# The difference of x1 and its shifted self: from GpSimd, reading SBUF, to VectorE, reading PSUM

## The chip, the cores and the metric

The kernel runs on all 8 cores of one Trainium2 chip, as one launch. The time is that of the slowest core, in device microseconds. A profiled execution gives a trace of each core; the rows below are those of its slowest, core 3. The engines are TensorE (PE in the rows; PEld is its weight load), VectorE (DVE), ScalarE (ACT), GpSimd (POOL) and SyncE (SP), which issues most of the DMAs.

## The reference, cut to what matters

Four blocks follow one another, each with a residual sum and a layer norm. The first layer (a scan, then the block that is changed here) is computed on every core for all 32 sequences of 256 tokens, since the second layer's attention needs statistics over all tokens. The second layer is computed on each core for its own four sequences.

```python
x = _layernorm(x + _L0_attn_ref(x, ...))    # scan over the tokens; its result is x1
# _L0_ffn_ref, with x = x1:
x_prev = jnp.concatenate([jnp.zeros((B, 1, C), x.dtype), x[:, :-1, :]], axis=1)
xr = mu_r * x + (1.0 - mu_r) * x_prev
xk = mu_k * x + (1.0 - mu_k) * x_prev
r = jax.nn.sigmoid(jnp.einsum('btc,dc->btd', xr, W_r))
k = jnp.einsum('btc,dc->btd', xk, W_k)
k_act = jnp.square(jax.nn.relu(k))
out = r * jnp.einsum('btc,dc->btd', k_act, W_v)
x = _layernorm(x + out)                     # x2
x = _layernorm(x + _L1_attn_ref(x, ...))    # needs statistics of x2 over all 8192 tokens
x = _layernorm(x + _L1_ffn_ref(x, ...))     # mixture of experts
```

The kernel forms the mixes as `x_prev + mu * (x - x_prev)`, so each token and channel needs the difference `x - x_prev` once.

## The kernel before, in words

The first layer goes over 16 chunks of 512 tokens (two sequences each). Every engine has its own program, and in each of them `steps` (L243 on) sets the order: for a step s it goes through a list of (when, stage) and emits the stage for chunk s - when. So the order on an engine is fixed; an instruction starts once all before it on its engine have started and its semaphore waits are met. A wait that is not met holds back everything behind it on that engine.

A chunk c passes these stages. PE makes the scan's output and the projection of x (`y`) in bank Y, ACT squares it (`squares`), POOL makes the root (`root1`, one operation of 128x4), ACT writes the normed x1 (`norm1`). In step c+1 PE turns x1 into bank X1 with four transposes, so that channels are partitions (`turn_x1`, L350, transposes on L356), and ACT copies the bank into the SBUF buffer x1T, one column to the right in each sequence (`copy_x1`, L527). Before the change POOL then subtracts x1T's columns 0 to T-1 from its columns 1 to T (`difference`, L786, tile diff). In step c+2 DVE makes xk and xr from diff (`mix`, L663), and PE multiplies xk (`k_pre`, L369). ACT takes its relu (L532); in step c+3 PE multiplies xr (`r_pre`, L375), DVE squares k (`square_k`, L671, tile k_sq), PE multiplies that (`value`, L384) and DVE makes the gate and the residual sum z (L679, L684). In step c+4 DVE takes statistics of z, and in steps c+5 and c+6 root, norm and `gram` (L404) follow.

PE's list for one step s is: `r_pre` of chunk s-3, `y` of s, `value` of s-3, `turn_x1` of s-1, `k_pre` of s-2, `gram` of s-6, `turn_x2` of s-6. DVE's is, beside the scan: `square_k` of s-3, `mix` of s-2, `stats2` of s-4, `gate` and `residual` of s-3.

Bank X1 has a second user. `turn_x2` (L408, transposes on L416) turns the normed x2 of the core's own chunks, 0 and 1 alone, into it; ACT copies them out (`copy_x2`). It is emitted in steps 6 and 7, behind the `turn_x1` of chunks 5 and 6 in the same step. The dict `in_bank` counts how many x1 and x2 have been put into the bank so far:

```python
need(e, x1_copied, in_bank["x1"])      # in turn_x1 and in turn_x2: ACT has copied every x1 put in so far
need(e, x2_copied, in_bank["x2"])
```

In `turn_x1` of chunk c that count is c. In `turn_x2` of chunk 0 it is 6 (the x1 of chunks 0 to 5 were put in), and of chunk 1 it is 7.

In steps 5 and 6 PE also multiplies into a bank that is not used yet (`await_k2`, L92) while it waits for k_sq. These products are not read.

Of the kernel before, what the change touches and what calls it, by code (L numbers as in the profile page):

```python
# [9 lines left out]
ALU = mybir.AluOpType  # L10
# [5 lines left out]
B, T, D = 32, 256, 128  # L16
# [33 lines left out]
def need(eng, sem, n):  # L50

    if n > 0:
        eng.wait_ge(sem, n)
# [98 lines left out]
def first_layer(nc, t, m, bank):  # L152
# [4 lines left out]
    with ExitStack() as ctx:  # L157
# [4 lines left out]
        bv = lambda ap: ap.rearrange("p (b t) -> p b t", b=BC)  # L162
# [31 lines left out]
        x1T = two("x1_ch_sb", (P, BC, T + 1))  # L194
        diff, xr, xk, kr, k2 = (two(n) for n in ("diff", "xr", "xk", "k_relu", "k_sq"))
# [7 lines left out]
        Y, X1, KP, RP, VP, PB, GP = bank[0:2], bank[2], bank[3], bank[4], bank[5], bank[6], bank[7]  # L203
# [16 lines left out]
        y_mm, s_ss, s_ve1, s_rstd1, normed1, x1_turned, x1_copied, s_diff, s_xk, s_xr = (sem(n) for n in (  # L220
            "y_mm", "square_sums_done", "var1_done", "rstd1_done", "normed1", "x1_turned", "x1_copied", "diff_done",
            "xk_done", "xr_done"))
# [11 lines left out]
        def normed(c):  # L234

            return m["tok"][:, c * TT:(c + 1) * TT, :] if c < OCH else x2k[c % 2]
# [6 lines left out]
        def steps(order):  # L243

            for s in range(NCH + DEPTH):
                for when, stage in order:
                    if isinstance(when, tuple) and when[0] == "part":  # L250
                        if s == when[2]:
                            stage(when[1])
                    elif isinstance(when, tuple):
                        u, r = divmod(s + when[1], UCH)
                        if r == 0 and (2 if when[0] == "later" else 1) <= u < NU:
                            stage(u + 1)
                    elif 0 <= s - when < NCH:
                        stage(s - when, (s - when) % 2)
# [35 lines left out]
        def _(e):  # L294
            in_bank = {"x1": 0, "x2": 0}
# [54 lines left out]
            def turn_x1(c, p):  # L350
                e.wait_ge(normed1, TT * (c + 1))
                need(e, x1_copied, in_bank["x1"])
                need(e, x2_copied, in_bank["x2"])
                in_bank["x1"] += 1
                for k in range(TT):
                    last = e.transpose(X1[:, k * P:(k + 1) * P], x1k[c % 3][:, k, :], sq("ident"))  # L356
                last.then_inc(x1_turned, 1)
# [29 lines left out]
            def turn_weights(_):  # L387
                e.wait_ge(s_k2, NCH)
                e.wait_ge(late_ready, 6)
                for b in range(3):  # L390
                    last = e.transpose(KP[:, b * P:(b + 1) * P], m["wrows"][:, b, :], sq("ident"))
                last.then_inc(weights_turned, 1)
# [15 lines left out]
            def turn_x2(c, p):  # L408
                if c >= OCH:
                    return  # L410
                e.wait_ge(n2.normed, TT * (c + 1))
                need(e, x1_copied, in_bank["x1"])
                need(e, x2_copied, in_bank["x2"])
                in_bank["x2"] += 1
                for k in range(TT):
                    last = e.transpose(X1[:, k * P:(k + 1) * P], normed(c)[:, k, 0:D], sq("ident"))  # L416
                last.then_inc(x2_turned, 1)
# [29 lines left out]
            def await_k2(c):  # L447
# [7 lines left out]
                (("part", 1, 19), raw_v), (("part", 2, 1), b_pre), (0, y), (("part", 3, 0), await_x),  # L455
                (("part", 2, 5), await_k2), (("part", 3, 6), await_k2), (3, value),
                (("part", 4, 1), delta_pre), (1, turn_x1), (("part", 0, 21), turn_weights), (2, k_pre), (6, gram),
                (6, turn_x2)
            ])
            e.wait_ge(dn_in, 16)  # L460
# [130 lines left out]
        def _(e):  # L591
# [58 lines left out]
            def h_low(i):  # L650
# [4 lines left out]
                        e.wait_ge(stacked[u - 1][q], 16 * 6)  # L655
                e.tensor_tensor(hl[:, :], h[:, :], hh[:, :].bitcast(F32), ALU.subtract).then_inc(s_hl, 1)

            def mix(c, p):

                e.wait_ge(s_diff, c + 1)  # L660
                for mu, dst, done, used in (("mu_k", xk, s_xk, k_mm), ("mu_r", xr, s_xr, r_mm)):
                    need(e, used, c - 1)
                    e.scalar_tensor_tensor(out=bv(dst[p][:, :]), in0=bv(diff[p][:, :]), scalar=m["cols"][:, COL[mu]:COL[mu] + 1],  # L663
                                           in1=x1T[p][:, :, 0:T], op0=ALU.mult, op1=ALU.add).then_inc(done, 1)
# [49 lines left out]
            for k in range(2):  # L714
# [41 lines left out]
            e.wait_ge(cols_in, 16)  # L756
            steps([
                (("scan", 4), decay_b), (("later", 2), state_early), (("part", 2, 3), h_low), (("part", 0, 5), center_bp),
                (("scan", 5), decay_sums), (3, square_k), (2, mix), (4, stats2), (("later", 3), shifted_early), (("part", 0, 20), center_late),
                (("part", 2, 0), shifted_early), (("later", 2), h_low), (("part", 2, 2), state_early),  # L760
                (("part", 4, 2), soft_sum), (3, gate), (("part", 3, 1), soft_sum),
                (("scan", 3), state_sums), (3, residual)
            ])
            c = NCH - 1
# [8 lines left out]
        @block.gpsimd  # L773
        def _(e):
            def root1(c, p):
                e.wait_ge(s_ss, TT * (c + 1))
                e.tensor_scalar(ve1[p][:, :], ss[p][:, :], 1.0 / D, EPS, ALU.mult, ALU.add).then_inc(s_ve1, 1)  # L777
                e.wait_ge(s_ve1, c + 1)
                need(e, normed1, TT * (c - 1))
                e.tensor_tensor(rstd1[p][:, :], ve1[p][:, :], power[:, :], ALU.pow).then_inc(s_rstd1, 1)  # L780

            def difference(c, p):
                e.wait_ge(x1_copied, c + 1)
                need(e, s_xk, c - 1)
                need(e, s_xr, c - 1)
                e.tensor_tensor(bv(diff[p][:, :]), x1T[p][:, :, 1:T + 1], x1T[p][:, :, 0:T], ALU.subtract).then_inc(s_diff, 1)  # L786

            def root2(c, p):
                n2.root(e, c, p)

            e.memset(hs[3 * HID:STK, :].bitcast(F32), 1.0).then_inc(h_ones_set, 1)
            e.memset(hs[0:3 * HID, 0:P].bitcast(F32), 0.0).then_inc(h_ones_set, 1)
            e.wait_ge(h_ones_set, 2)
            e.memset(power[:, :], -0.5).then_inc(n2.power_set, 1)
            n2.setup(e)
            e.wait_ge(n2.power_set, 4)
            e.wait_ge(early_in, 16)
            e.tensor_tensor(wd_sum[:, :], sq("Wd"), sq("ident"), ALU.add).then_inc(wd_ready, 1)
            e.wait_ge(wd_ready, 2)
            e.tensor_scalar(mean_d[:, :], mean_d[:, :], 1.0 / D, None, ALU.mult).then_inc(wd_ready, 1)  # L800
            e.wait_ge(wd_ready, 3)
            e.tensor_scalar(wd[:, :], wd_sum[:, :], 1.0, mean_d[:, 0:1], ALU.mult, ALU.add).then_inc(wd_ready, 1)
            e.wait_ge(wc4_ready, 1)
            e.tensor_scalar(mean_c4[:, :], mean_c4[:, :], 1.0 / D, None, ALU.mult).then_inc(wc4_ready, 1)
            e.wait_ge(wst_ready, 1)
            e.tensor_scalar(mean_c[:, :], mean_c[:, :], 1.0 / D, None, ALU.mult).then_inc(wst_ready, 1)
            e.wait_ge(wst_ready, 2)
            e.tensor_scalar(wst_raw[:, :], wst_raw[:, :], 1.0, mean_c[:, 0:1], ALU.mult, ALU.add).then_inc(wst_ready, 1)
            e.wait_ge(wc4_ready, 2)
            e.tensor_scalar(wc4[:, :], wc4_raw[:, :], 1.0, mean_c4[:, 0:1], ALU.mult, ALU.add).then_inc(wc4_ready, 1)  # L810
            e.wait_ge(wst_ready, 3)
            e.tensor_copy(wst_hi[:, :], wst_raw[:, :]).then_inc(wst_ready, 1)
            e.wait_ge(wst_ready, 4)
            e.wait_ge(scol_in, 16)
            e.tensor_scalar(wst_part, wst_hi[:, :].bitcast(F32), scol[0:STK, 3:4], None, ALU.mult).then_inc(wst_rest, 1)
            e.wait_ge(wst_rest, 1)
            e.tensor_tensor(wst[:, :], wst_raw[:, :], wst_part, ALU.subtract).then_inc(wst_ready, 1)
            e.tensor_copy(m["identb"][:, :], sq("ident")).then_inc(ident_cast, 1)
            e.wait_ge(edges_set, EDGES)

            def load_select(_):
                e.dma_start(m["sel"][:, :, :], t["select"]).then_inc(sel_in, 16)

            steps([
                (("part", 0, 5), load_select), (6, root2), (1, root1), (2, difference)
            ])
            e.wait_ge(sel_in, 16)

# [697 lines left out]
```

## Time and profile before

| | before |
|---|---|
| median of 3 runs | 211.56 us (211.43 to 212.74) |
| profiled execution: its time, its span on the slowest core | 211.27 us, 209.5 us |
| spans of the 8 cores | 208.2 to 209.5 us |
| mean granted TensorE clock of the cores | 0.992 to 0.998 |
| busy over the span: PE, DVE, ACT, POOL | 195.4, 162.2, 144.0, 115.8 us |

The profiled execution's time has 1.8 us around the span of core 3. The first layer takes about the first 121 us of the span, the second the rest. Busy shares are averages over both; what the change touches lies between 24 and 121 us.

### The profile page before, as it was taken

To read this page: it belongs to the slowest core of one execution; us is meant where nothing else is said; L and a number is where in the kernel's file an instruction comes from. 1 tells how busy PE (TensorE), PEld (TensorE's weight loads), DVE (VectorE), ACT (ScalarE), POOL (GpSimd) and SP (SyncE) were. 2 spreads that over 40 slices of the span, in tenths; PEclk is the share of its full clock that TensorE was granted. 3 is DMA by queue.
4 is the path that set the end of the run, shared out by engine and by line. 5 is a ranking of instruction groups with operands and counts; after the bars stand their busy time and mean duration, and the time that the engine had idled before them with its cause. 6 is when DMAs were issued, how large, how long until landed. Compare 5 with 4: busy or idle time off the path is not lost. (4 is left out here: it accounts for less than half of the span.)

```text
span 209.5 us, 3985 instructions; the slowest of 8 cores (208.2 to 209.5 us)
## 1 busy us (share of the span) xinstructions
PE 195.4 (93%) x1195; PEld 145.2 (69%) x1195; DVE 162.2 (77%) x455; ACT 144.0 (69%) x431; POOL 115.8 (55%) x149
## 2 busy tenths in 40 slices
PE   7789999998999999999999988999999999999980
PEld 6536767876889988999988855778786454554450
DVE  1079769899998999999889955757996645798844
ACT  3157899877979998999986678678997723330200
POOL 7072234789745596876675438836998131231202
PEclk9999999999999999999999999999999999999998
DMA  4999963430140003200000000000000199998101
GB/s 70 282 301 303 268 249 78 84 64 3 39 104 13 2 0 87 68 3 0 0 2 3 2 0 0 5 2 0 0 0 3 25 175 217 215 217 180 40 14 50
DMA packets 9620, 16.58 MB, mean 79 GB/s; under 512 B 1786, under 2 KB 5854, under 8 KB 8958
## 3 DMA queue, kind: packets, MB, share of 16 engines
q1 hardware_dynamic: 9088, 15.80, 29.9%
q0 software_dynamic: 112, 0.39, 1.2%
q8 instruction: 10, 0.16, 0.3%
q10 hardware_dynamic: 398, 0.12, 0.3%
q14 instruction: 12, 0.10, 0.2%
HBM read 13.69 MB, written 0.66 MB: 68 GB/s over the span
## 5 line engine op out<-in xcount | busy, mean ns | idle before, releaser
L1307 POOL TENSOR_TENSOR relu_sq<-relu 128x512 f32<-128x512 f32 x23 | 24.6, 1089 | 23.6 <-ACT relu L1251 23.5
L1251 ACT ACTIVATE relu<-bank 128x512 f32<-128x512 f32 x36 | 20.6, 597 | 15.3 <-PE bank L1148 15.0
L521 ACT ACTIVATE x_tok<-bank,rstd 128x128 f32<-128x128 f32 x64 | 18.2, 366 | 3.2 <-issue 2.7
L134 POOL TENSOR_TENSOR norm_rstd<-norm_var_eps,norm_power 128x4 f32<-128x4 f32 x16 | 19.2, 1200 | 2.0
L777 POOL TENSOR_SCALAR var_eps<-square_sum 128x4 f32<-128x4 f32 x16 | 3.9, 244 | 29.7 <-ACT square_unused L513 29.7
L384 PE MATMUL bank<-squares,k_sq 128*128 128x128 f32 x128 | 17.9, 283 | 1.4 <-DVE k_sq L671 1.2
L786 POOL TENSOR_TENSOR diff<-x_ch_sb 128x512 f32<-128x512 f32 x16 | 18.3, 1141 | 1.2 <-ACT x_ch_sb L527 1.2
L149 ACT ACTIVATE x_tok<-z,norm_rstd 128x128 f32<-128x128 f32 x54 | 17.3, 402 | 1.9 <-POOL norm_rstd L134 1.9
L780 POOL TENSOR_TENSOR rstd<-var_eps,power 128x4 f32<-128x4 f32 x16 | 17.5, 1092 | 1.3
L404 PEld LDWEIGHTS bank<-x_tok 128*128 128x128 f32 x112 | 14.5, 191 | 5.3 <-issue 5.3
L1085 PE MATMUL bank<-x_hi,up_hi 128*128 128x512 f32 x36 | 17.8, 495 | 0.0
L513 ACT ACTIVATE square_unused<-bank 128x128 bf16<-128x128 f32 x64 | 17.1, 303 | 0.8 <-PE bank L346 0.6
L384 PEld LDWEIGHTS bank<-squares,k_sq 128*128 128x128 f32 x128 | 15.5, 191 | 2.8 <-DVE k_sq L671 2.5
L317 PE MATMUL bank<-wd_centered,x_ch 128*128 128x128 f32 x128 | 17.3, 278 | 0.0
L375 PEld LDWEIGHTS bank<-squares,xr 128*128 128x128 f32 x128 | 15.9, 192 | 1.9 <-issue 1.6
L375 PE MATMUL bank<-squares,xr 128*128 128x128 f32 x128 | 16.9, 275 | 0.0
L317 PEld LDWEIGHTS bank<-wd_centered,x_ch 128*128 128x128 f32 x128 | 15.6, 192 | 1.6 <-issue 0.8
L369 PE MATMUL bank<-xk,squares 128*128 128x512 f32 x32 | 16.4, 595 | 0.0
L513 ACT ACTIVATION_READ_ACCUMULATOR square_unused<-bank 128x1 f32 x64 | 15.1, 236 | 0.0
L663 DVE SCALAR_TENSOR_TENSOR xk<-diff,channel_columns,x_ch_sb 128x512 f32<-128x512 f32 x16 | 11.9, 745 | 3.8 <-POOL diff L786 3.5
L404 PE MATMUL bank<-x_tok 128*128 128x129 f32 x112 | 14.8, 276 | 0.0
L1148 PE MATMUL bank<-x_lo,up_hi 128*128 128x512 f32 x36 | 14.3, 397 | 0.0
(227 smaller groups left out, 500.5 us busy)
## 6 DMA issues: line engine op xcount, KB each, us to landing
weights_wide<-combine_rows SPq DMA_DIRECT2D x10, 512.0 KB, 14.4
x_ch<-in_xT SPq DMA_DIRECT2D x3, 1024.0 KB, 12.7
h_stacked<-h_hi SPq DMA_DIRECT2D x24, 64.0 KB, 2.0
up_raw<-in_up SPq DMA_DIRECT2D x1, 1152.0 KB, 18.2
dn<-in_dn SPq DMA_DIRECT2D x1, 1152.0 KB, 20.0
x_ch<-in_xT SPq DMA_DIRECT2D x2, 512.0 KB, 8.3
h_stacked<-h_lo SPq DMA_DIRECT2D x12, 64.0 KB, 2.0
out<-up_raw SPq DMA_DIRECT2D x4, 128.0 KB, 1.9
```

The lines of the kernel that those rows point to most:

```text
L134: pool.tensor_tensor(self.rstd[par][:, :], self.ve[par][:, :], self.power[:, :], ALU.pow).then_inc(self.rstd_done, 1)
L317: last = e.matmul(Y[p][:, k * P:(k + 1) * P], xT[:, c * CH + k * P:c * CH + (k + 1) * P], wd[:, :], start=(k == 0), stop=False, skip_group ...
L375: last = e.matmul(RP[:, k * P:(k + 1) * P], xr[p][:, k * P:(k + 1) * P], sq("W_r"), start=True, stop=True)
L384: last = e.matmul(VP[:, k * P:(k + 1) * P], k2[p][:, k * P:(k + 1) * P], sq("W_v"), start=True, stop=True)
L404: last = e.matmul(GP[:, 0:D + 1], normed(c)[:, k, 0:D], normed(c)[:, k, :], start=(c == 0 and k == 0), stop=(c == NCH - 1 and k == TT - 1) ...
L513: e.activation(junk[:, k, :], Y[p][:, k * P:(k + 1) * P], ACT.Square, accum_out=ss[p][:, k:k + 1]).then_inc(s_ss, 1)
L521: e.activation(x1k[c % 3][:, k, :], Y[p][:, k * P:(k + 1) * P], ACT.Copy, scale=rstd1[p][:, k:k + 1]).then_inc(normed1, 1)
L780: e.tensor_tensor(rstd1[p][:, :], ve1[p][:, :], power[:, :], ALU.pow).then_inc(s_rstd1, 1)
L786: e.tensor_tensor(bv(diff[p][:, :]), x1T[p][:, :, 1:T + 1], x1T[p][:, :, 0:T], ALU.subtract).then_inc(s_diff, 1)
L1085: e.matmul(U[g % 3][:, :], m["up_hi"][:, j, :], xh[c][:, :], start=True, stop=False, skip_group_check=True)
L1251: e.activation(r[g % NR][:, :], U[g % 3][:, :], ACT.Relu).then_inc(s_r, 1)
L1307: e.tensor_tensor(h2[g % NH][:, :], r[g % NR][:, :], r[g % NR][:, :], ALU.mult).then_inc(s_h2, 1)
```

## The change

POOL's `difference` is gone. DVE has one instead: it subtracts x1T's columns 0 to T-1 in SBUF from the turned x1 in bank X1 in PSUM, and writes the same tile diff. It is in the list of steps right in front of `mix`, for the same chunk. It waits for `copy_x1` of the chunk, since x1T's shifted columns come from there. Bank X1 is now read by DVE too, so both `turn_x1` and `turn_x2` also wait until as many differences are done as x1 were put into the bank.

```diff
--- before.py
+++ after.py
@@ -350,6 +350,7 @@
             def turn_x1(c, p):
                 e.wait_ge(normed1, TT * (c + 1))
                 need(e, x1_copied, in_bank["x1"])
+                need(e, s_diff, in_bank["x1"])
                 need(e, x2_copied, in_bank["x2"])
                 in_bank["x1"] += 1
                 for k in range(TT):
@@ -410,6 +411,7 @@
                     return
                 e.wait_ge(n2.normed, TT * (c + 1))
                 need(e, x1_copied, in_bank["x1"])
+                need(e, s_diff, in_bank["x1"])
                 need(e, x2_copied, in_bank["x2"])
                 in_bank["x2"] += 1
                 for k in range(TT):
@@ -655,6 +657,11 @@
                         e.wait_ge(stacked[u - 1][q], 16 * 6)
                 e.tensor_tensor(hl[:, :], h[:, :], hh[:, :].bitcast(F32), ALU.subtract).then_inc(s_hl, 1)
 
+            def difference(c, p):
+                e.wait_ge(x1_turned, c + 1)
+                e.wait_ge(x1_copied, c + 1)
+                e.tensor_tensor(bv(diff[p][:, :]), bv(X1[:, :]), x1T[p][:, :, 0:T], ALU.subtract).then_inc(s_diff, 1)
+
             def mix(c, p):
 
                 e.wait_ge(s_diff, c + 1)
@@ -756,7 +763,7 @@
             e.wait_ge(cols_in, 16)
             steps([
                 (("scan", 4), decay_b), (("later", 2), state_early), (("part", 2, 3), h_low), (("part", 0, 5), center_bp),
-                (("scan", 5), decay_sums), (3, square_k), (2, mix), (4, stats2), (("later", 3), shifted_early), (("part", 0, 20), center_late),
+                (("scan", 5), decay_sums), (3, square_k), (2, difference), (2, mix), (4, stats2), (("later", 3), shifted_early), (("part", 0, 20), center_late),
                 (("part", 2, 0), shifted_early), (("later", 2), h_low), (("part", 2, 2), state_early),
                 (("part", 4, 2), soft_sum), (3, gate), (("part", 3, 1), soft_sum),
                 (("scan", 3), state_sums), (3, residual)
@@ -778,12 +785,6 @@
                 e.wait_ge(s_ve1, c + 1)
                 need(e, normed1, TT * (c - 1))
                 e.tensor_tensor(rstd1[p][:, :], ve1[p][:, :], power[:, :], ALU.pow).then_inc(s_rstd1, 1)
-
-            def difference(c, p):
-                e.wait_ge(x1_copied, c + 1)
-                need(e, s_xk, c - 1)
-                need(e, s_xr, c - 1)
-                e.tensor_tensor(bv(diff[p][:, :]), x1T[p][:, :, 1:T + 1], x1T[p][:, :, 0:T], ALU.subtract).then_inc(s_diff, 1)
 
             def root2(c, p):
                 n2.root(e, c, p)
@@ -822,7 +823,7 @@
                 e.dma_start(m["sel"][:, :, :], t["select"]).then_inc(sel_in, 16)
 
             steps([
-                (("part", 0, 5), load_select), (6, root2), (1, root1), (2, difference)
+                (("part", 0, 5), load_select), (6, root2), (1, root1)
             ])
             e.wait_ge(sel_in, 16)
 
```

On PE nothing moves, but two waits are added. These are its instructions from `turn_x1` of chunk 5 to `r_pre` of chunk 4 (step 6 and the first of step 7). Before:

```order
L356 MATMUL bank2<-squares,x1_tok2 128x128 [waits x1_copied,normed1]
L356 MATMUL bank2<-squares,x1_tok2 128x128 x3
L369 MATMUL bank3<-xk0,squares 128x512 [waits ksq_done,xk_done]
L404 MATMUL bank7<-x2_own_tok 128x129 [waits norm2_normed,pos_done,abs_done]
L404 MATMUL bank7<-x2_own_tok 128x129 x3
L416 MATMUL bank2<-squares,x2_own_tok 128x128 [waits x1_copied,norm2_normed]
L416 MATMUL bank2<-squares,x2_own_tok 128x128 x3
L375 MATMUL bank4<-squares,xr0 128x128 [waits tanh_done,xr_done]
L375 MATMUL bank4<-squares,xr0 128x128 x3
```

And now:

```order
L357 MATMUL bank2<-squares,x1_tok2 128x128 [waits diff_done,x1_copied,normed1]
L357 MATMUL bank2<-squares,x1_tok2 128x128 x3
L370 MATMUL bank3<-xk0,squares 128x512 [waits ksq_done,xk_done]
L405 MATMUL bank7<-x2_own_tok 128x129 [waits norm2_normed,pos_done,abs_done]
L405 MATMUL bank7<-x2_own_tok 128x129 x3
L418 MATMUL bank2<-squares,x2_own_tok 128x128 [waits diff_done,x1_copied,norm2_normed]
L418 MATMUL bank2<-squares,x2_own_tok 128x128 x3
L376 MATMUL bank4<-squares,xr0 128x128 [waits tanh_done,xr_done]
L376 MATMUL bank4<-squares,xr0 128x128 x3
```

The transposes of x2 into bank2, which is X1 (L416 before, L418 now), also wait for diff_done; the count that they wait for is 6, the differences of chunks 0 to 5. No instruction has another place.

On DVE this is the end of step 6 and the start of step 7, where the difference of chunk 5 (diff1, since buffers alternate) is made. Before:

```order
L679 SCALAR_TENSOR_TENSOR z0<-tanh_half_r1,bank5 128x512 [waits norm2_normed,tanh_done,v_mm]
L684 SCALAR_TENSOR_TENSOR z0<-z0,x1_tok0 128x512 [waits vr_done]
L614 SCALAR_TENSOR_TENSOR delta_sum_bounded<-delta,a_columns 128x256 [waits exp_pos_done,exp_neg_done,delta_done]
L614 SCALAR_TENSOR_TENSOR delta_sum_bounded<-delta,a_columns 128x256
L671 SCALAR_TENSOR_TENSOR k_sq0<-bank3,k_relu0 128x512 [waits v_mm,krelu_done]
L663 SCALAR_TENSOR_TENSOR xk1<-diff1,channel_columns,x1_ch_sb1 128x512 [waits k_mm,diff_done]
L663 SCALAR_TENSOR_TENSOR xr1<-diff1,channel_columns,x1_ch_sb1 128x512 [waits r_mm]
```

And now:

```order
L686 SCALAR_TENSOR_TENSOR z0<-tanh_half_r1,bank5 128x512 [waits norm2_normed,tanh_done,v_mm]
L691 SCALAR_TENSOR_TENSOR z0<-z0,x1_tok0 128x512 [waits vr_done]
L616 SCALAR_TENSOR_TENSOR delta_sum_bounded<-delta,a_columns 128x256 [waits exp_pos_done,exp_neg_done,delta_done]
L616 SCALAR_TENSOR_TENSOR delta_sum_bounded<-delta,a_columns 128x256
L678 SCALAR_TENSOR_TENSOR k_sq0<-bank3,k_relu0 128x512 [waits v_mm,krelu_done]
L663 TENSOR_TENSOR diff1<-bank2,x1_ch_sb1 128x512 [waits x1_copied,x1_turned]
L670 SCALAR_TENSOR_TENSOR xk1<-diff1,channel_columns,x1_ch_sb1 128x512 [waits k_mm,diff_done]
L670 SCALAR_TENSOR_TENSOR xr1<-diff1,channel_columns,x1_ch_sb1 128x512 [waits r_mm]
```

The difference of chunk 5 stands behind all of step 6 and behind k_sq of chunk 4; xk, which waits for its own engine's diff_done, follows it.

## Rows read from the trace of the kernel before

**Rows 1.** The page's head and one group (busy us, mean ns | idle).

```profile
span 209.5 us, 3985 instructions; the slowest of 8 cores (208.2 to 209.5 us)
...
L786 POOL TENSOR_TENSOR diff<-x_ch_sb 128x512 f32<-128x512 f32 x16 | 18.3, 1141 | 1.2 <-ACT x_ch_sb L527 1.2
```

**Rows 2.** Busy us by stretch: PE, PEld, DVE, ACT, POOL, then clock.

```profile
90.00:100.00 10.00, 10.00 (x80) 9.04 (x80) 8.90 (x26) 9.18 (x37) 7.13 (x11) 1.00 0.01 2
```

**Rows 3.** PE's timeline: start us, length us, line, operation, [idle <-releaser].

```profile
52.19 1.16 PE L384 MATMUL bank<-squares,k_sq 128*128 128x128 f32 x8 [0.93 <-DVE k_sq L671]
...
55.38 0.60 PE L416 MATMUL bank<-squares,x_own_tok 128*128 128x128 f32 x4
...
62.32 0.60 PE L416 MATMUL bank<-squares,x_own_tok 128*128 128x128 f32 x4
...
75.66 1.16 PE L384 MATMUL bank<-squares,k_sq 128*128 128x128 f32 x8
...
81.22 1.16 PE L384 MATMUL bank<-squares,k_sq 128*128 128x128 f32 x8
...
91.90 1.10 PE L384 MATMUL bank<-squares,k_sq 128*128 128x128 f32 x8
```

**Rows 4.** DVE's timeline, the first part of the loop.

```profile
39.30 0.75 DVE L663 SCALAR_TENSOR_TENSOR xk<-diff,channel_columns,x_ch_sb 128x512 f32<-128x512 f32 x1 [0.65 <-POOL diff L786]
...
41.82 0.65 DVE L679 SCALAR_TENSOR_TENSOR z<-tanh_half_r,bank 128x512 f32<-128x512 f32 x1
42.51 1.42 DVE L684 SCALAR_TENSOR_TENSOR z<-z,x_tok 128x512 f32<-128x512 f32 x1
...
48.84 1.51 DVE L647 TENSOR_TENSOR_SCAN b_cum<-ones_scan,b_shift 128x256 f32<-128x256 f32 x2
...
51.46 0.68 DVE L671 SCALAR_TENSOR_TENSOR k_sq<-bank,k_relu 128x512 f32<-128x512 f32 x1
...
57.78 0.66 DVE L671 SCALAR_TENSOR_TENSOR k_sq<-bank,k_relu 128x512 f32<-128x512 f32 x1
```

**Rows 5.** DVE's timeline, the second part of the loop and its end.

```profile
68.25 0.69 DVE L671 SCALAR_TENSOR_TENSOR k_sq<-bank,k_relu 128x512 f32<-128x512 f32 x1 [0.72 <-ACT k_relu L532]
...
72.55 1.26 DVE L647 TENSOR_TENSOR_SCAN b_cum<-ones_scan,b_shift 128x256 f32<-128x256 f32 x2
...
74.92 0.68 DVE L671 SCALAR_TENSOR_TENSOR k_sq<-bank,k_relu 128x512 f32<-128x512 f32 x1
75.93 0.75 DVE L663 SCALAR_TENSOR_TENSOR xk<-diff,channel_columns,x_ch_sb 128x512 f32<-128x512 f32 x1 [0.33 <-POOL diff L786]
...
80.49 0.68 DVE L671 SCALAR_TENSOR_TENSOR k_sq<-bank,k_relu 128x512 f32<-128x512 f32 x1
...
84.90 0.68 DVE L671 SCALAR_TENSOR_TENSOR k_sq<-bank,k_relu 128x512 f32<-128x512 f32 x1
...
110.69 0.68 DVE L671 SCALAR_TENSOR_TENSOR k_sq<-bank,k_relu 128x512 f32<-128x512 f32 x1
111.29 0.73 DVE L663 SCALAR_TENSOR_TENSOR xk<-diff,channel_columns,x_ch_sb 128x512 f32<-128x512 f32 x1
```

**Rows 6.** ACT's and POOL's timelines, one row each.

```profile
61.63 0.60 ACT L532 ACTIVATE k_relu<-bank 128x512 f32<-128x512 f32 x1 [0.26 <-PE bank L369]
...
42.34 1.03 POOL L786 TENSOR_TENSOR diff<-x_ch_sb 128x512 f32<-128x512 f32 x1
```

**Rows 7.** DVE's groups by line, 110 us to the end: a subtraction from PSUM.

```profile
L1409 DVE TENSOR_TENSOR x_lo<-bank,x_hi 128x512 fp32r<-128x512 f32 x2 | 1.4, 691 | 1.1 <-ACT x_hi L1241 1.1
```

**Rows 8.** PE's timeline at start and end; clock (seventh column) after.

```profile
1.19 6.28 PE L92 MATMUL bank<-ones_scan 128*128 128x256 f32 x16 [1.19 <-DVE x_own_tok L717]
...
9.72 1.13 PE L92 MATMUL bank<-ones_scan 128*128 128x256 f32 x4
...
203.51 0.44 PE L1191 MATMUL bank<-squares,x_own_ch 128*128 128x128 f32 x2 [0.30 <-DVE x_own_ch L1437]
...
208.00:209.00 1.00, 0.00 (x0) 0.00 (x0) 0.00 (x0) 0.00 (x0) 0.00 (x0) 0.50 0.14 39
```

## The prediction

> **What bounds the kernel now.** I read the page first: the span is 209.5 us, and the difference on POOL is 16 operations, 18.3 us of POOL's time [rows 1]. Then the busy time by stretch: in the steady part of the first layer PE is busy 10.00 us of 10, DVE 8.90, ACT 9.18, POOL 7.13, at the full granted clock [rows 2]. So PE bounds the loop there, and the engine that gets the work has 1.10 us in 10 to spare. Last the timelines. PE's product of k_sq marks the steps: from 81.22 to 91.90 two steps take 10.68, so 5.34 each [rows 3]. DVE's own step, where it waits for nothing, is 80.49 to 84.90, so 4.41 [rows 5]. Earlier, while DVE also does the scan, it is the later one: at 52.19 PE had idled 0.93 for k_sq [rows 3], and at 75.66 and 81.22 its product starts 0.06 and 0.05 after k_sq's end (74.92 + 0.68, 80.49 + 0.68) [rows 3, 5]. The rows to watch are PE's two turns of x2, at 55.38 and 62.32 [rows 3]: nothing holds them up today.
>
> **Price of one difference on DVE.** The trace of before has no such operation in the loop. A subtraction of the same size with one input from PSUM takes 691 ns at the kernel's end [rows 7]. Inside the loop an operation that nothing on its own engine needs lets the next start 0.60 after it (110.69 to 111.29 [rows 5]); one whose result the next needs takes 0.69 (gate at 41.82, residual at 42.51 [rows 4]). The mix needs the difference, so I take 0.70, between 0.60 and 0.75 (691 ns and some 0.05 for the semaphore, as from k_sq's end at 52.14 to PE's start at 52.19 [rows 3, 4]). The 16 on POOL cost nothing on the path except where DVE waits for them or is blocked by them, below.
>
> **What goes.** DVE waits for POOL's difference in front of xk, 0.65 at 39.30 and 0.33 at 75.93 [rows 4, 5]; the copy that DVE will wait for instead is a step old by then. And the residual sum at 42.51 takes 1.42, where POOL's difference runs from 42.34 to 43.37 [rows 4, 6]; it ends 0.56 after POOL does, so it was held. Against the 0.65 of the gate in front of it, it lost 0.77; the two scans at 48.84 took 1.51, where the same take 1.26 at 72.55, so 0.25 more [rows 4, 5]. The Trainium skill says this too (SBUF — State Buffer, "Who interferes with whom"): a VectorE instruction with two SBUF inputs and a GpSimd instruction that reads SBUF exclude one another for a whole instruction. By that rule alone the kernel would gain; the trace agrees that the hold exists, and the first rival below prices it from these rows.
>
> **The wait that the change adds.** `turn_x1` now waits for the difference of the chunk before. DVE makes it right behind k_sq, while PE multiplies that k_sq for 1.10 to 1.16 us [rows 3], so 0.70 is hidden there; without that cover it would cost up to 0.70 a chunk. `turn_x2` is another matter. It asks for as many differences as x1 were put into the bank, in step 6 for six. The sixth, of chunk 5, is issued by DVE in step 7, behind all of step 6 and behind k_sq of chunk 4. On PE, `turn_x2` stands in front of everything of step 7, so all of that is held; ACT is held at its copy of x2, and with it the next norm. Nothing waits in a ring: k_sq of chunk 4 needs a product that PE issued before.
>
> **The sum**, as delays of PE against its rows:
>
> 1. Up to k_sq at 51.46 DVE loses two differences and gains the 0.65, 0.77 and 0.25: 1.40 - 1.67 = -0.27.
> 2. First turn of x2. k_sq of chunk 4 starts at 57.78 - 0.27 + 0.70 = 58.21. The difference starts 0.60 later and lets PE go 0.70 after that: 59.51 instead of 55.38, **+4.13** (item 1 is in it). PE's visible wait is some 4.4, since it also arrives 0.27 earlier.
> 3. Second turn. Now PE leads the chain: `k_pre` of chunk 5, relu (61.63 to 62.23 [rows 6]), k_sq 0.05 later, difference 0.60 later, 0.70 until PE goes. That is 63.58 by the old clock, against 62.32: **+1.26**, together 5.39. The steps after are PE's, as k_sq at 68.25 waits 0.72 for relu [rows 5].
> 4. DVE's two scan steps. k_sq at 74.92 comes 0.70 later than PE's delay, and the product at 75.66 had 0.01 to spare beyond the 0.05: **+0.69**. The next one, at 81.22, gets 0.70 less the 0.33 wait for POOL: **+0.38**. Together 6.46, with k_sq at 86.95.
> 5. The end. DVE's step becomes 4.41 + 0.70 = 5.11, under PE's 5.34, so PE leads in the middle. But k_sq of the last step at 110.69 is six DVE steps after 80.49: 86.95 + 6 x 5.11 = 117.61, +6.92. The last xk (111.29) starts 0.60 + 0.70 later, +7.62, and DVE runs without a gap into the tail from there. That is **+1.15** more. Sum **7.6**.
>
> With 0.60 for a difference, the same steps give about 6.2; with 0.75, 8.3.
>
> **The clock.** PE would stand idle for over 4 us. The trace shows what that can do at one place only, the end: on core 3 the last matmul ends at 203.95, and the granted clock is 0.50 from 208 on, that is 1.2 instead of 2.4 GHz [rows 8]. So 4.05 us after the last matmul it was low, and the forecast wait is a little longer. Eight cores need not fall alike, but the slowest sets the time. The price: at the start 16 matmuls took 6.28, where four of the kind later took 1.13 [rows 8]; 6.28 - 4 x 1.13 = 1.8. The two ends are 0 (it does not fall) and all of PE's work between the turns at half speed, 62.32 - 55.38 = 6.9 [rows 3]; I take 1.8, the row that is nearest to a PE coming back from idleness. The Trainium skill (TensorE: Matmul & The Clock Gate, Part 1) states that an idle array falls back to 1.2 GHz and that activity brings 2.4 GHz back.
>
> **Forecast.** 7.6 + 1.8 = 9.4 on the profiled execution's 211.27 gives 220.7; the median is 0.29 above that execution, so 211.56 + 9.4 = **221.0**.
>
> **The rivals.**
>
> - *Faster: the freed port wins.* The holds and the waits for POOL go, and `turn_x2`'s count is met in time. Then PE gains the 0.93 that it idled at 52.19 and little else, since PE leads after that: about 210.6. For it: the 1.42 at 42.51. Against it: it decides at 55.38, where six differences would have to be done, while DVE only starts k_sq of chunk 4 at 57.78 [rows 3, 4]. Chance 0.03.
> - *DVE's load alone, without the stall*, because the count that `turn_x2` waits for is not the one I read. Then DVE runs from 51.19 to k_sq at 74.92 with 23.46 - 0.72 + 4 x 0.70 = 25.54, so PE goes at 77.47 instead of 75.66, and steps 4 and 5 as above lead to xk at 114.6 instead of 111.29: +3.3, 214.9. For it: it is the plain reading of the change. Against it: the order of the changed program shows diff_done at that turn. Chance 0.09; a part of it, with 0.60 for a difference and the waits saved, ends within 1%.
> - *Stalls, but the clock holds on all cores*: 211.56 + 7.6 = 219.2. For it: the only fall in the rows lies after the last matmul, none inside the run. Against it: 4.4 is more than 4.05, and one core of eight that falls is enough. Chance 0.22.
> - *The clock falls and stays low between the turns*: up to 211.56 + 7.6 + 6.9 = 226. Chance 0.05.
> - *The forecast*: 0.60. The difference not being made on DVE at all is left with 0.01.
>
> The range reaches from 217.0 (stalls, a cheap difference at 217.8, and a first stall that is 0.8 shorter) to 224.0 (9.4 with the dear difference and twice the clock's price: 8.3 + 3.6 = 11.9 is 223.5). About 1% is what a measurement of this kernel can tell from no change. Faster by more: 0.03; within: 0.03; slower: 0.94.
>
> **What would show it.** In the profile after, PE has two waits at the turn of x2 (L418) put down to DVE's difference (L663), of about 4.4 and 1.3; ACT waits at the copy of x2. DVE's differences last 0.65 to 0.69, and no residual sum takes over 0.75. The granted clock shows a stretch at 0.50 behind the first wait, in some cores at least. PE's product of k_sq waits again at the last scan step, by some 0.7. If the wait at L418 is missing, the forecast falls; if it is there and the clock stays at 1.00, the second number of it does.

## The result, and the profile after

The changed kernel takes 223.00 us (median of 4 runs, 222.44 to 223.19), the kernel before in the same measurement 212.15 (4 runs, 211.43 to 213.56). The ratio on record is 1.0487, with an interval of 1.0437 to 1.0537; the two medians alone give 1.051. Forecast were 221.0 and +9.4 us; measured are +10.9 between these two medians. (Executions in which the cores of one die all ran slower, or whose time lay over 1.5% above the fastest of their kernel, are left out of the ratios, and the trace of e1 below is of one that was left out, since two of its cores came late to the loop.)

The page of the profiled execution (222.44 us): its head, the engines' busy times, and the clock in 40 slices:

```profile
span 219.0 us, 3998 instructions; the slowest of 8 cores (217.8 to 219.0 us)
...
PE 198.2 (91%) x1195; PEld 147.2 (67%) x1195; DVE 169.8 (78%) x471; ACT 144.6 (66%) x431; POOL 95.6 (44%) x133
...
PEclk9999999999669999999999999999999999999998
```

DVE has 7.6 us more, POOL 20.2 less, and the clock has a dent where the forecast put it. PE's timeline on core 7, the slowest (start, length, line, operation, [idle before <-releaser]), with the operations of [rows 3]:

```profile
50.99 1.16 PE L385 MATMUL bank<-squares,k_sq 128*128 128x128 f32 x8 [0.81 <-DVE k_sq L678]
...
53.33 1.05 PE L405 MATMUL bank<-x_own_tok 128*128 128x129 f32 x8
58.58 1.08 PE L418 MATMUL bank<-squares,x_own_tok 128*128 128x128 f32 x4 [4.19 <-DVE diff L663]
...
64.82 1.11 PE L385 MATMUL bank<-squares,k_sq 128*128 128x128 f32 x8
...
69.49 0.63 PE L418 MATMUL bank<-squares,x_own_tok 128*128 128x128 f32 x4 [1.38 <-DVE diff L663]
...
77.46 1.11 PE L385 MATMUL bank<-squares,k_sq 128*128 128x128 f32 x8
...
83.58 1.16 PE L385 MATMUL bank<-squares,k_sq 128*128 128x128 f32 x8 [0.64 <-DVE k_sq L678]
...
89.32 1.16 PE L385 MATMUL bank<-squares,k_sq 128*128 128x128 f32 x8 [0.16 <-DVE k_sq L678]
...
120.28 1.16 PE L385 MATMUL bank<-squares,k_sq 128*128 128x128 f32 x8 [0.84 <-DVE k_sq L678]
```

Both turns of x2 wait for DVE's difference, 4.19 and 1.38. DVE's timeline on the same core shows why, with the difference behind k_sq each time:

```profile
57.17 0.67 DVE L678 SCALAR_TENSOR_TENSOR k_sq<-bank,k_relu 128x512 f32<-128x512 f32 x1
57.76 0.68 DVE L663 TENSOR_TENSOR diff<-bank,x_ch_sb 128x512 f32<-128x512 f32 x1
...
67.96 0.68 DVE L678 SCALAR_TENSOR_TENSOR k_sq<-bank,k_relu 128x512 f32<-128x512 f32 x1
68.56 0.68 DVE L663 TENSOR_TENSOR diff<-bank,x_ch_sb 128x512 f32<-128x512 f32 x1
...
88.58 0.68 DVE L678 SCALAR_TENSOR_TENSOR k_sq<-bank,k_relu 128x512 f32<-128x512 f32 x1
...
119.55 0.68 DVE L678 SCALAR_TENSOR_TENSOR k_sq<-bank,k_relu 128x512 f32<-128x512 f32 x1
```

And PE's clock on cores 7 and 6 (stretch; busy us of PE, PEld, DVE, ACT, POOL; granted clock; DMA). Core 7 first:

```profile
56.00:57.00 1.00, 0.00 (x0) 0.00 (x0) 1.00 (x3) 0.00 (x0) 0.00 (x0) 0.96 0.53 131
57.00:58.00 1.00, 0.00 (x0) 0.00 (x0) 1.00 (x3) 0.00 (x0) 0.00 (x0) 0.50 0.29 73
...
63.00:64.00 1.00, 1.00 (x9) 0.83 (x6) 0.00 (x0) 0.00 (x0) 0.00 (x0) 0.63 0.00 0
```

Core 6:

```profile
57.00:58.00 1.00, 0.00 (x0) 0.00 (x0) 1.00 (x3) 0.00 (x0) 0.00 (x0) 1.00 0.34 81
58.00:59.00 1.00, 0.35 (x3) 0.39 (x4) 0.96 (x2) 0.00 (x0) 0.00 (x0) 0.95 0.54 128
...
62.00:63.00 1.00, 1.00 (x14) 0.51 (x7) 0.00 (x0) 0.00 (x0) 0.00 (x0) 0.85 0.47 110
```

PE's last matmul before the wait ended at 54.38 on core 7. PE stood idle for 4.0 to 4.2 us on each of the eight cores, and the clock went from 1.00 to 0.50 (1.2 GHz), for nearly 7 us on cores 3, 4 and 7 and some 3.4 on the others.

**The measure for what follows.** Whole times scatter by about 1% from call to call, and the cores do not come to the loop alike: the first product of k_sq is at 33.4 to 34.8 us in the kernel before, and as late as 38.8 on one core of e1. So I take on each core the time from PE's first product of k_sq to its first product of the tile gram, which begins the second layer. In the kernel before, on core 7, with the products of k_sq and the turns of x2 that are compared below:

```profile
34.44 1.13 PE L384 MATMUL bank<-squares,k_sq 128*128 128x128 f32 x8
...
51.82 1.16 PE L384 MATMUL bank<-squares,k_sq 128*128 128x128 f32 x8 [0.93 <-DVE k_sq L671]
...
55.01 0.60 PE L416 MATMUL bank<-squares,x_own_tok 128*128 128x128 f32 x4
...
58.82 1.11 PE L384 MATMUL bank<-squares,k_sq 128*128 128x128 f32 x8
...
61.95 0.60 PE L416 MATMUL bank<-squares,x_own_tok 128*128 128x128 f32 x4
...
69.89 1.10 PE L384 MATMUL bank<-squares,k_sq 128*128 128x128 f32 x8
...
75.29 1.16 PE L384 MATMUL bank<-squares,k_sq 128*128 128x128 f32 x8
...
80.85 1.16 PE L384 MATMUL bank<-squares,k_sq 128*128 128x128 f32 x8
...
122.70 0.91 PE L1089 MATMUL bank<-gram,wqkv_centered_ch 128*128 128x129 f32 x6 [0.66 <-PEq L157]
```

From the first row to the last that is 88.26 on core 7, and it is 88.25 to 88.29 on all eight. I call it the loop time. After, core 7 has 33.84 to 132.58, 98.74; five cores have 97.8 to 98.0, three 98.7 to 99.0. So the loop lost 9.6 to 10.7 us.

| kernel | loop time, us | whole time, ratio to before |
|---|---|---|
| before | 88.3 | 1 |
| after | 97.8 to 99.0 | 1.049 [1.044, 1.054] |
| e1: after, x2 turned late | 92.6 (two cores 93.2) | 1.019 [1.012, 1.026] |
| e2: before, x2 turned late | 90.5 (three cores 92.2) | 1.023 [1.012, 1.034] |
| e3: after, PE kept busy in the wait | 96.3 to 96.4 | 1.038 [1.031, 1.045] |
| e4: before, the wait alone | 92.3 (three cores 93.6 to 93.8) | 1.023 [1.015, 1.030] |
| e5: after, x2 turned one step later | 91.4 | 1.014 [1.007, 1.020] |
| e6: before, x2 turned one step later | 89.7 (one core 90.4) | 1.007 [1.003, 1.012] |
| e7: before, no difference | 85.9 to 86.8 | 0.992 [0.988, 0.997] |
| e8: before, x2 waits for POOL's difference | 90.1 (one core 90.5) | 1.010 [1.006, 1.015] |
| e9: before, difference ahead of root1 | 95.0 to 98.6 | none; two undisturbed executions 223.8 and 225.1 |

### The profile page after: what moved, and what is told of

It reads as the page before. It is cut to its first block and busy times, and to the rows that moved or that the text cites. A ratio compares the mean times of both kernels' runs of the same rounds, so it can differ in the third digit from the quotient of the medians.

```text
span 218.9 us, 3998 instructions; the slowest of 8 cores (217.8 to 219.0 us)
## 1 busy us (share of the span) xinstructions
PE 198.5 (91%) x1195; PEld 147.5 (67%) x1195; DVE 170.0 (78%) x471; ACT 144.6 (66%) x431; POOL 95.3 (44%) x133
## 5 line engine op out<-in xcount | busy, mean ns | idle before, releaser
L784 POOL TENSOR_SCALAR var_eps<-square_sum 128x4 f32<-128x4 f32 x16 | 4.3, 266 | 57.3 <-ACT square_unused L515 57.3
L134 POOL TENSOR_TENSOR norm_rstd<-norm_var_eps,norm_power 128x4 f32<-128x4 f32 x16 | 17.5, 1096 | 2.0
L376 PEld LDWEIGHTS bank<-squares,xr 128*128 128x128 f32 x128 | 16.7, 201 | 1.9 <-issue 1.7
L317 PE MATMUL bank<-wd_centered,x_ch 128*128 128x128 f32 x128 | 17.8, 283 | 0.1
L376 PE MATMUL bank<-squares,xr 128*128 128x128 f32 x128 | 17.7, 284 | 0.0
L686 DVE SCALAR_TENSOR_TENSOR z<-tanh_half_r,bank 128x512 f32<-128x512 f32 x16 | 10.7, 667 | 6.5 <-PE bank L385 6.5
L1087 PE MATMUL bank<-x_hi,up_lo 128*128 128x512 f32 x36 | 14.2, 395 | 0.0
```

The costliest lines, as they stand in the source:

```text
L317: last = e.matmul(Y[p][:, k * P:(k + 1) * P], xT[:, c * CH + k * P:c * CH + (k + 1) * P], wd[:, :], start=(k == 0), stop=False, skip_group ...
L376: last = e.matmul(RP[:, k * P:(k + 1) * P], xr[p][:, k * P:(k + 1) * P], sq("W_r"), start=True, stop=True)
L1087: e.matmul(U[g % 3][:, :], m["up_lo"][:, j, :], xh[c][:, :], start=False, stop=False, skip_group_check=True)
```

## The experiments

**Without the wait: the turns of x2 moved to step 17, behind the last mix (e1, and e2 as its control).** In PE's and ACT's lists of the changed kernel, and of the kernel before:

```diff
-                ... (6, gram), (6, turn_x2)
+                ... (("part", 0, 17), turn_x2), (6, gram), (("part", 1, 17), turn_x2)
```

> The changed kernel, with the two turns of x2 moved behind the last mix (step 17), when no x1 is left to come into the bank; all else as in the change. Theory A (the cost is the wait at the turns of x2, the slow clock behind it, and a smaller part from DVE's load): no wait at the turns, granted clock 1.00 throughout, DVE's load alone is left, +3.3 us over the kernel before as the prediction priced that rival, so about 215, ratio 1.013 to 1.020. Theory B (DVE's load costs nearly all, the wait only shows it): with the wait gone PE waits for k_sq and xk instead, 219 us or more.

> The control for the run before: the kernel before, with the same two turns moved to step 17. The turns take 0.6 us each wherever they stand, so within 0.5 us of the kernel before under both theories. If it differs by more, the move itself has a price, which must be taken off the run before.

The move takes 5.2 to 6.4 us off the changed kernel's loop, and without the wait the whole times are 216.9 and 217.5, not 219 or more as the second theory has it. But the control is not neutral: on five cores it costs the kernel before 2.2. That expectation missed. Of the 2.2 us, 1.3 arise at the end, where both turns now stand in one step and the second waits until ACT has copied the first out of the bank (e2, core 6, PE's timeline):

```profile
115.31 0.63 PE L414 MATMUL bank<-squares,x_own_tok 128*128 128x128 f32 x4 [0.59 <-ACT x_own_ch L549]
```

The other 0.9 arises before the tenth product of k_sq. In e2 on core 6 DVE's timeline has residual sums of 1.46, 1.29 and 1.47 us (the last one shown), which POOL's difference overlaps; the rows before have 0.67 to 0.81 in these steps. DVE's rows, then POOL's, then PE's:

```profile
73.13 1.47 DVE L681 SCALAR_TENSOR_TENSOR z<-z,x_tok 128x512 f32<-128x512 f32 x1
```

```profile
72.54 1.50 POOL L783 TENSOR_TENSOR diff<-x_ch_sb 128x512 f32<-128x512 f32 x1
```

```profile
75.85 1.16 PE L384 MATMUL bank<-squares,k_sq 128*128 128x128 f32 x8 [1.62 <-DVE k_sq L668]
```

The sum ends at 74.60, 0.56 after POOL's difference, the same lag as in [rows 4, 6]. That k_sq comes late, and the step before PE's product at 75.85 takes 7.1 us instead of 5.4. A small shift of PE thus made DVE and POOL meet where they had missed each other. In e1, where POOL makes no difference, that step takes 7.1 us as well: there DVE's own differences, some 0.7 each, take the place of the holds. So the 2.1 us that remain between e1 and e2 are what DVE's load costs beyond POOL's holds.

The clock is the other miss, as e1 was to keep 1.00. On two cores of e1 and three of e2 it fell to 0.50 for 3.4 us behind that wait of 1.62 to 1.64 us; on core 1 of e2 PE resumed at 75.84 and the clock fell at 76.70. The step that follows took 7.04 us there, instead of 5.75 in e1 and 5.37 in e2. These are the two and three cores of the table.

**The same with a smaller move: x2 turned one step later (e5, and e6 as its control).** The turn goes in front of `k_pre` of the next step, and the x1 turn of those two steps behind `k_pre`, so that the differences asked for are made by then. ACT's copies move in the same way. PE's list:

```diff
-                ... (1, turn_x1), ..., (2, k_pre), (6, gram), (6, turn_x2)
+                ... (1, turn_x1_first), ..., (7, turn_x2), (2, k_pre), (1, turn_x1_behind), (6, gram)
```

> The changed kernel with the turn of x2 of chunk c one step later (step c+7), ahead of k_pre, and the x1 turn of that one step behind k_pre; so the bank is asked for where the difference has just been made, and PE's work stays in the loop. Theory A: no wait at the turns of x2 over 0.3 us, granted clock 1.00, DVE's load left: from the first product of k_sq to the second layer's first product 88.26 us in the kernel before and 98.74 to 99.00 in the changed one where the clock fell (97.83 on core 0); here 90.5 to 92, so +2.3 to +3.7. Theory B (DVE's load sets most of it): 95 or more.

> The control of the run before: POOL's difference, the same new place of x2's turns. Theory A: within 1 us of 88.26, the rest being where POOL's difference happens to meet a residual sum on DVE (each meeting costs up to 0.8). The gap to the run before is DVE's load alone, some 2 us.

In e5, here on core 7, PE's timeline has no wait at either turn:

```profile
60.06 0.60 PE L426 MATMUL bank<-squares,x_own_tok 128*128 128x128 f32 x4
...
65.92 0.60 PE L426 MATMUL bank<-squares,x_own_tok 128*128 128x128 f32 x4
```

DVE's timeline has the fourth k_sq and the eighth 25.23 us apart:

```profile
51.42 0.68 DVE L694 SCALAR_TENSOR_TENSOR k_sq<-bank,k_relu 128x512 f32<-128x512 f32 x1
...
76.65 0.68 DVE L694 SCALAR_TENSOR_TENSOR k_sq<-bank,k_relu 128x512 f32<-128x512 f32 x1
```

The loop is 6.4 to 7.6 us shorter than that of the changed kernel, 1.7 longer than its control's and 3.1 longer than that of the kernel before. The control lost 1.4, more than the 1 us expected, so the place of the turn is not free either. But part of what the control lost is POOL's, and e5 has no difference on POOL: DVE waits for it, and a residual sum is held (e6, core 7, DVE's timeline):

```profile
68.90 0.75 DVE L679 SCALAR_TENSOR_TENSOR xk<-diff,channel_columns,x_ch_sb 128x512 f32<-128x512 f32 x1 [1.32 <-POOL diff L802]
...
73.79 1.46 DVE L700 SCALAR_TENSOR_TENSOR z<-z,x_tok 128x512 f32<-128x512 f32 x1
```

So DVE's load without the stall costs 1.7 us if all that the control lost is taken off, and 3.1 if nothing is; these runs do not part it further.

**The stall without the slow clock (e3).** While it waits in step 6, PE multiplies into an unused bank; the products are not read:

```diff
+                if c == 0:
+                    e.wait_ge(s_bbar, 4)
+                    keep_clock(e, sq("ident"), xT[:, 0:CH], PB, 4)
                 need(e, x1_copied, in_bank["x1"])
                 need(e, s_diff, in_bank["x1"])
```

> The changed kernel, with four products of 128x512 that nobody reads put in front of the first turn of x2 (into a bank that is free there), about 3.4 us of PE's 4.2 us of idleness. Theory A: the order and the wait's end are the same, PE idles 0.8 us there instead of 4.2, the granted clock stays at 1.00 on all cores, and the 1.5 to 2.6 us that the slow clock cost between the first turn and the next product of k_sq come back: about 220.6 us, ratio to before 1.038 to 1.042. Theory C (the slow clock's time is hidden, since DVE and ACT set the pace there): 223 us as the changed kernel.

PE's timeline on core 6:

```profile
54.27 3.60 PE L92 MATMUL bank<-x_ch,squares 128*128 128x512 f32 x8
58.63 0.63 PE L421 MATMUL bank<-squares,x_own_tok 128*128 128x128 f32 x4 [0.76 <-DVE diff L666]
...
62.47 1.10 PE L385 MATMUL bank<-squares,k_sq 128*128 128x128 f32 x8
```

The turn comes as late as after (58.65 on that core), the granted clock stays at 1.00, and the product of k_sq follows 3.84 us later, against 5.44 after on core 6, 6.24 on core 7, and 3.81 before (55.01 to 58.82 on core 7). The loop is 8.05 longer than before. So the stall and DVE's load cost 8.05, and the slow clock adds 1.5 to 2.7, by core. The rival that DVE and ACT hide the slow clock is out.

**The wait without DVE's load (e4).** In the kernel before, POOL still makes the difference, and `turn_x2` waits for the k_sq that stands ahead of the awaited difference in DVE's order:

```diff
                 e.wait_ge(n2.normed, TT * (c + 1))
+                need(e, s_k2, c + 5)
                 need(e, x1_copied, in_bank["x1"])
```

> The kernel before, with POOL's differences, and one wait more: the turn of x2 of chunk c waits until DVE has made k_sq of chunk c+4, which is the instruction just ahead of the difference in the changed kernel. So the wait alone, without DVE's load. Theory A: PE goes at the first turn some 3.1 to 3.3 us later than before (58.44 and a hand-over against 55.38) and at the second 0.7 to 1.0 us later still, +4 us if the clock holds and +5.5 to +6.5 if it falls: 215.5 to 218. Theory B: with DVE unburdened the steps behind catch up, at most 213.

PE waits 3.00 and 0.62 at the turns. The view names no releaser for the first wait, but DVE's k_sq ends 0.10 before PE starts (core 7: 58.27 + 0.66 = 58.93). Core 7, where the clock stays, first DVE and then PE, and core 0, where it falls at about 57.3:

```profile
58.27 0.66 DVE L672 SCALAR_TENSOR_TENSOR k_sq<-bank,k_relu 128x512 f32<-128x512 f32 x1
```

```profile
59.03 0.63 PE L417 MATMUL bank<-squares,x_own_tok 128*128 128x128 f32 x4 [3.00 <-issue]
...
62.87 1.11 PE L384 MATMUL bank<-squares,k_sq 128*128 128x128 f32 x8
```

```profile
57.62 1.09 PE L417 MATMUL bank<-squares,x_own_tok 128*128 128x128 f32 x4 [3.00 <-issue]
...
62.91 1.10 PE L384 MATMUL bank<-squares,k_sq 128*128 128x128 f32 x8
```

Both expected cases are there in one run: +4.0 on five cores, and +5.3 to +5.5, a little under the 5.5 to 6.5 expected, on the three where the clock fell in the same wait of 3.00. One added wait, with no work moved, makes the kernel 2.3% slower (1.5 to 3.0).

**A wait for a difference that POOL makes (e8).** As the change, but for the turns of x2 alone, and POOL keeps the work:

```diff
                 need(e, x1_copied, in_bank["x1"])
+                need(e, s_diff, in_bank["x1"])
                 need(e, x2_copied, in_bank["x2"])
```

> The kernel before with the changed kernel's added wait at the turns of x2 alone, while POOL makes the difference. POOL makes that of chunk 5 from 55.02 to 56.12, so PE is held from 55.38 to some 56.2, and 0.8 to 0.9 at the second turn, with no fall of the clock: +1.7, 89.5 to 90.2 between the marks. If the line itself were the cost, whoever makes the difference, it would be +5 or more.

The first turn, on core 7:

```profile
55.94 0.63 PE L417 MATMUL bank<-squares,x_own_tok 128*128 128x128 f32 x4 [0.73 <-POOL diff L787]
```

The waits are 0.73 and 0.68 us, the clock holds in the loop, which is 1.8 longer (2.3 on one core), as expected: POOL has the sixth difference over 3 us earlier than DVE's list allows. The price of the wait thus hangs on what stands ahead of the awaited instruction.

**What the difference costs on POOL (e7).** It is left out, and the mixes read x1 in its place:

```diff
-                (("part", 0, 5), load_select), (6, root2), (1, root1), (2, difference)
+                (("part", 0, 5), load_select), (6, root2), (1, root1)
```

> The kernel before without POOL's difference; the mixes take x1 itself in its place, so that part of the computation is left out. It is the most that taking the difference off POOL can give. Theory A: only the 0.93 us that PE idles before one product of k_sq and the 0.31 near the end can go, so 87.0 to 87.5 between the two marks and 0.8 to 1.2 us less in all. Rival (the waits for POOL and the held VectorE instructions, 3.5 and 1.2 us, lie on the path): 84 to 86.

The loop is 1.5 to 2.4 us shorter, more than the 0.8 to 1.2 expected; three cores, at 85.9, reach the rival's range, so some of the holds and waits for POOL do lie on the path. PE's step from the third product of k_sq to the fourth takes 5.7 us instead of 6.9 (PE's 0.93 of idleness was there, [rows 3]), and the steps from the eighth product on lose 0.8 more, 0.5 of it near the end, where another residual sum had been held (1.16 at 108.58 on core 6). The step from the second product to the third differs by core, 5.8 to 6.6 us against 6.03 before, and with it the loop; on core 7 PE waits 0.43 there for a DMA. So a difference that costs nothing would be worth 1.5 to 2.4 us here: the most that this change could have gained.

**An attempt at a faster kernel (e9).** If POOL's difference is late, it can go ahead of root1:

```diff
-                (("part", 0, 5), load_select), (6, root2), (1, root1), (2, difference)
+                (("part", 0, 5), load_select), (6, root2), (2, difference), (1, root1)
```

> The kernel before, with one change of order: GpSimd makes the difference ahead of root1 instead of behind it, so that the difference is done about 1.0 us earlier in every step and root1 as much later. Measured from the first product of k_sq to the second layer's first product (88.3 us before), where the kernel without the difference took 85.9 to 86.8. Theory that what the difference on GpSimd costs is its late end: DVE's wait of 0.33 us for it goes in nearly every step, TensorE's 0.82 us for k_sq of the fourth step goes at least in part, and the time is 0.5 to 1.5 us shorter (87.8 to 86.8), as long as root1's end stays ahead of norm1. Rival that the cost is the hold of DVE while GpSimd runs, wherever it runs: within 0.3 us of before, since the residual sums or the mixes are then held at other places. Loss: if ScalarE waits for root1 in the steps, norm1 comes later and the last residual sums with it: 88.5 to 90.

It is much slower, beyond the loss that was allowed for: from the tenth product of k_sq on, a step takes 5.95 us instead of 5.3. The loop also begins later, at 36.5 to 40.0 us instead of 33.4 to 34.8, and on every core the clock falls once more between 28.6 and 45.3 us; how much of the whole time these two make was not taken apart. One step on core 6, POOL's timeline and then ACT's:

```profile
85.02 1.06 POOL L786 TENSOR_TENSOR diff<-x_ch_sb 128x512 f32<-128x512 f32 x1 [1.85 <-ACT x_ch_sb L527]
86.05 0.63 POOL L777 TENSOR_SCALAR var_eps<-square_sum 128x4 f32<-128x4 f32 x1
86.76 1.01 POOL L780 TENSOR_TENSOR rstd<-var_eps,power 128x4 f32<-128x4 f32 x1
...
91.02 1.04 POOL L786 TENSOR_TENSOR diff<-x_ch_sb 128x512 f32<-128x512 f32 x1 [1.61 <-ACT x_ch_sb L527]
```

```profile
87.80 1.14 ACT L521 ACTIVATE x_tok<-bank,rstd 128x128 f32<-128x128 f32 x4 [1.22 <-POOL rstd L780]
...
90.29 0.66 ACT L527 ACTIVATE x_ch_sb<-bank 128x512 f32<-128x512 f32 x1
```

The order made a chain from step to step: the difference waits for ACT's copy of x1, root1 stands behind the difference, the norm waits for root1 (1.22), the turn for the norm, and the next copy for the turn. From 85.02 to 91.02 each link waits for the one before. In the old order root1 stands behind the difference of a chunk one older, so the same chain has a step more to close in. No kernel here beats the one before while it computes everything.

## Why the prediction was right, and where it was off

The theory was that the change costs through one wait that it adds on PE, with DVE's load a smaller and the clock a third part. e5 (no wait: 91.4), e4 (only the wait: +4.0 or +5.4) and e3 (no slow clock: +8.05) show each part by itself, with the reserve that e5 also moves the turn. By the forecast's own steps, on core 7 (before: first k_sq product at 34.44, turns at 55.01 and 61.95; after: 33.84, 58.58 and 69.49). The first step needs one row more of the kernel before, from DVE's timeline, ahead of the first k_sq; POOL's difference runs there from 31.94 to 33.17:

```profile
31.65 2.06 DVE L614 TENSOR_TENSOR_SCAN delta_sum_bounded<-delta,a_columns 128x256 f32<-128x256 f32 x2
```

1. *Up to the fourth k_sq, -0.27*: measured -0.23 (50.99 - 33.84 = 17.15, before 51.82 - 34.44 = 17.38), and PE's wait there is 0.81 instead of 0.93. No residual sum takes over 0.75: their mean is 696 ns, 780 before. That the number comes out is in part luck. The sum has the two differences behind the second and third k_sq; a third one stands behind the first, and it is made good by a hold that the sum does not list. DVE's two scans ahead of the first k_sq, while POOL's difference runs, took 2.06 before and take 1.27 after. The Trainium skill (SBUF — State Buffer, "Who interferes with whom") has VectorE's instructions with two SBUF inputs excluded while GpSimd reads SBUF; the long sums go with POOL's difference, after and in e7, and the trace agrees.
2. *First turn, +4.13*: measured 24.74 - 20.57 = **+4.17**.
3. *Second turn, +1.26*: measured 1.54 on top of the first turn and the clock. The step took 0.05 for the hand-over from DVE's difference (0.70 from its start to PE's), by the row of k_sq at 52.14. Here the difference ends at 69.24 and PE starts at 69.49, 0.93 after its start. Most of the 0.28 is that.
4. *The scan steps, +0.69 and +0.38*: measured +0.72 (77.46 to 83.58 is 6.12, before 5.40) and **+0.18** (83.58 to 89.32 is 5.74, before 5.56). The second is too large in the forecast: it took off the 0.33 wait for POOL, but not a residual sum of 0.81 in that step, which now takes 0.69. The other 0.1 is not placed.
5. *The end, +1.15*: measured 1.4. DVE's six steps took 119.55 - 88.58 = 30.97, forecast 30.66: 5.16 for one, not 5.11. Steps 1 to 5 sum to 8.0 instead of 7.6, and e3, which has them alone, gives 8.05.
6. *The clock, +1.8*: it fell on all eight cores, and the price was mis-sized. From the turn to the next product of k_sq it cost 2.43 on core 7 (6.24 against 3.81), 2.65 on core 3, 2.4 on core 4, and 1.5 to 1.6 on cores 0, 1, 2, 5 and 6. The slowest core sets the time, so the term should have been 2.65. The row it was taken from, 16 matmuls at the start, does not show the clock: the view reads 1.00 in that stretch (core 3, 3 to 6 us), so that the clock made it slow was assumed. And it is one value for a price that differs by core. The Trainium skill (TensorE: Matmul & The Clock Gate, Part 1) has an idle array fall back to 1.2 GHz, and the trace agrees.

8.0 and 2.65 make 10.7, which is what core 3 lost in the loop (99.00 - 88.27) and what the medians show within 0.2. That second agreement is partly luck: between the two profiled executions the span of the slowest core grew by 9.5 only (209.5 to 219.0), as core 3 came to the loop 1.3 us earlier, while the time around the span grew from 1.8 to 3.4, which no trace here explains. The time was 2.0 above the forecast: 1.3 from the two terms, the steps and the clock, and 0.6 because a fourth run of the kernel before (213.56) lifted its median from 211.56 to 212.15.

Of the rivals, *the freed port* fails at the point named for it, the turn of x2; but what it prices is real, 1.5 to 2.4 us in e7. *DVE's load alone* was put at +3.3, and was wrong about the wait. Its price is not refuted: without the wait e5 is 3.1 above the kernel before, and only against the controls, which have POOL's holds, do e5 and e1 give 1.7 and 2.1. Its 25.54 from DVE's fourth k_sq to the eighth measured 25.23 in e5 (51.42 to 76.65 on core 7). *The clock holds* is refuted in after, but e4 shows how near it was: with 3.00 us of idleness five of eight cores kept it. Nor does a shorter wait make it safe: in e1 and e2 five of 16 cores lost it behind a wait of 1.6.

## What to carry to other kernels

When an operation moves to another engine, list every instruction that waits on its result or on its buffer's release, and for each ask where the new engine's program has it: here a buffer's second user, used twice in the whole run, cost, with the clock, at least twice what the moved work did (6.4 to 7.6 us between e5 and the changed kernel, against at most 3.1). A wait on an engine that works in order costs by what stands ahead of the awaited instruction (3.00 or 0.73 in e4 and e8, for nearly the same condition), and a reordering can close a chain from step to step (e9). Run the control of every rearrangement: moving the turn of x2 cost the kernel before 1.4 and 2.2 us. And look where the control loses them: only what the controlled run loses too, such as the 1.3 at the end of e2, can be taken off.

## What was not expected of the hardware

- After the same stall the clock fell at different moments: on core 7 about 2.5 us after PE's last matmul (54.38 to about 56.9), on core 6 about 4.3 us after it. On cores 1, 2, 5 and 6 it fell only once PE worked again, by 0.1 to 1.1 us: on core 5 PE resumed at 59.39, the clock was 1.00 up to 60, 0.76 from 60 to 61 and 0.50 from 61 to 63. So a stall's price is a spread over the cores, and it can lie behind the stall.
- The two turns of x2 came 0.14 and 0.25 us after the end of the difference that they waited for (58.44 to 58.58, 69.24 to 69.49), but the product of k_sq, which also followed idleness, 0.05 after k_sq [rows 3, 4]. Why they differ is open.
- Whether DVE is held by POOL is settled by fractions of a microsecond: the same two operations meet in e2 three times in a row, and before once and barely in the same steps.
